# Second attention and quantised gated FFN of a two-layer network, joined into one block

**Profile.** The page is one execution under the profiler, slowest core; times in us unless marked ns, Lnnn a source line. Parts: engine busy times, 40 slices in busy tenths (PEclk is TensorE's granted clock), DMA queues, the critical chain, the costliest instruction groups (busy, mean ns, idle before and its releaser), DMA issues. The chain is left out here.

```text
span 610.7 us, 15681 instructions
## 1 busy us (share of the span) xinstructions
PE 517.1 (85%) x5603; PEld 325.5 (53%) x5604; DVE 477.3 (78%) x1175; ACT 405.0 (66%) x867; POOL 318.0 (52%) x414
## 2 busy tenths in 40 slices
PE   2887999999999987899828899999589999995344
PEld 2343788888888866889613444555323333333103
DVE  2996899999999953758477677777688999956696
ACT  3673999999999983457644455555237888883334
POOL 1630888888888884562104788888433111113002
PEclk9895999999999996999978999999758999997555
DMA  9000000000122110000004300000000000000001
GB/s 228 18 0 1 6 6 9 4 6 15 37 71 66 32 33 2 1 0 3 0 1 62 42 11 17 14 16 16 11 7 12 13 4 2 3 3 0 1 1 69
DMA packets 13697, 12.86 MB, mean 21 GB/s; under 512 B 5099, under 2 KB 11254, under 8 KB 13398
## 3 DMA queue, kind: packets, MB, share of 16 engines
q1 hardware_dynamic: 13622, 11.88, 8.4%
HBM read 7.55 MB, written 1.05 MB: 14 GB/s over the span
## 5 line engine op out<-in xcount | busy, mean ns | idle before, releaser
L473 POOL TENSOR_TENSOR p_lo<-p,p_hi 128x512 f16<-128x512 f32 x128 | 148.0, 1158 | 37.9 <-ACT p L445 33.2
L1377 DVE TENSOR_REDUCE neg_max<-wide 128x2 f32<-128x512 f32 x128 | 84.2, 685 | 5.5 <-PE wide L1281 3.6
L1357 ACT ACTIVATE arena_v<-wide 128x512 f32<-128x512 f32 x128 | 76.3, 599 | 15.7 <-PE wide L1299 12.6
L443 ACT ACTIVATE p_hi<-wide 128x512 f16<-128x512 f32 x128 | 76.4, 597 | 11.9 <-PE wide L392 7.7
L487 DVE TENSOR_REDUCE neg_max<-wide 128x4 f16<-128x1024 f32 x64 | 78.4, 1224 | 5.3 <-PE wide L370 1.1
L1112 ACT ACTIVATE arena_v<-wide 128x256 f32<-128x256 f32 x128 | 49.1, 384 | 49.4 <-PE wide L1077 34.7
L1214 POOL TENSOR_TENSOR mix<-mix,arena_v 128x256 f32<-128x256 f32 x96 | 69.8, 727 | 16.9 <-DVE arena_v L1170 5.4
L445 ACT ACTIVATE p<-wide 128x512 f32<-128x512 f32 x128 | 76.9, 601 | 0.0
L1170 DVE SCALAR_TENSOR_TENSOR arena_v<-arena_v,gate,wide 128x256 f32<-128x256 f32 x128 | 58.6, 478 | 23.0 <-ACT arena_v L1112 18.7
L411 PE MATMUL wide<-arena_v,p_hi 128*128 128x65 f16 x512 | 54.7, 195 | 4.3 <-POOL p_lo L473 4.0
L1281 PE MATMUL wide<-arena_o,arena_v 64*128 64x256 f16 x256 | 54.4, 299 | 2.6 <-PEq L1064 1.3
(11 more groups left out here) (271 smaller groups left out, 1336.0 us busy)
## 6 DMA issues: line engine op xcount, KB each, us to landing
shift_rows<-neg_max_t SPq DMA_DIRECT2D x128, 0.5 KB
arena_v<-in_f_w SPq DMA_DIRECT2D x8, 256.0 KB, 2.9
arena_o<-ctx_halves SPq DMA_DIRECT2D x12, 128.0 KB
arena_v<-arena_o SPq DMA_DIRECT2D x96, 16.0 KB
xres<-in_x SPq DMA_DIRECT2D x1, 1024.0 KB, 8.7
out<-xres SPq DMA_DIRECT2D x4, 256.0 KB, 2.3
arena_o<-in_ctx_t SPq DMA_DIRECT2D x1, 768.0 KB, 5.9
arena_v<-in_ctx_tok SPq DMA_DIRECT2D x4, 192.0 KB, 2.7
```

The costliest lines, as they stand in the source:

```text
L443: nc.scalar.activation(p_hi[:, s % RING, cols], score_bank[s % 2][:, cols], ACT.Exp, scale=SCALE0)
L473: nc.gpsimd.tensor_tensor(p_lo[:, s % RING, cols], p32[:, s % 2, cols], p_hi[:, s % RING, cols], ALU.subtract).then_inc(lo_ready, 1)
L1357: nc.scalar.activation(p1[:, s % RING1, :], score_bank[s % 2][:, :], ACT.Exp, scale=SCALE1).then_inc(p1_ready, 1)
L1377: nc.vector.tensor_reduce(neg_max1[:, g, QT * j:QT * j + QT], max_bank[s % 2][:, :].rearrange("p (q k) -> p q k", q=QT), AX.X, ALU.max, ne ...
```

**Old kernel.**

| what | value |
|---|---|
| median of 3 runs | 611.55 us (610.91 to 612.24) |
| the profiled execution's own time, and its span | 612.46 us, 610.7 us |
| busy: TensorE, VectorE, ScalarE, GpSimd | 517.1, 477.3, 405.0, 318.0 us |
| attention in steady state (500 to 510 us): TensorE, VectorE, ScalarE busy in 10 us | 10.00, 9.68, 8.43 us, granted clock 1.00 |
| FFN (580 to 590 us): the same | 7.27, 9.63, 5.32 us, granted clock 0.50 |
| L487 VectorE, maximum over 128x1024 in the first attention, x64 | mean 1224 ns |
| L1516 GpSimd, power over 128x4 | mean 1067 ns |
| L1524 GpSimd, addition over 128x512 | mean 1418 ns |

**Task.**

```python
xn, xfn = layernorm(x, ln_g, ln_b), layernorm(ctx, tln_g, tln_b)     # second attention, 16 heads of width 8
q, k, v = xn @ q_w + q_b, xfn @ k_w + k_b, xfn @ v_w + v_b
w = softmax(einsum('bthd,bnhd->btnh', q, k) / sqrt(8), axis=2)
x = x + einsum('btnh,bnhd->bthd', w, v)
z = layernorm(x)                                                     # gated FFN, 352 hidden units
xq = fake_quant(z, sigmoid(clip_x) * max(abs(z)) / 127)              # one scale for the whole tensor
h = silu(xq @ wq(w_gate).T) * (xq @ wq(w_up).T)
h = fake_quant(h, sigmoid(clip_down) * max(abs(h)) / 127)            # again one scale for all
x = x + h @ wq(w_down).T                                             # wq: weights quantised by rows
```

**Modification.** Maxima are taken for two units at once, from two PSUM tiles of two banks each. Values and shift lie in the two halves of one bank, with waits that keep their writes and reads apart, and the values have one buffer in place of two. Maxima run 18 units ahead. ScalarE's copies of shift and values come before the exponential of their step. Normalisation for the FFN is done within the attention, batch by batch (on GpSimd for all but the last), with its maximum on VectorE; the weights' transposes and copies also move into the attention's steps. The FFN follows in the same block, with six units of 1024 columns in place of twelve of 512, two of the six multiplied on GpSimd, and roundings shared between VectorE and ScalarE. In the first attention and at the second one's start some semaphores are merged.

```diff
-        score_bank, max_bank, y_bank, shift_bank, yt_bank = banks[0:2], banks[2:4], banks[4:6], banks[6], banks[7]
-        LEAD_MAX, LEAD_SHIFT, LAG_PV, LAG_Y, LAG_YT, LAG_FINISH = 14, 8, 5, 8, 10, 11
+        score_bank, max_bank, y_bank, shift_bank, yt_bank = (banks[0:2], wide[1:3], banks[6][:, 0:S], banks[6][:, S:S + P],
+                                                             banks[7])
+        LEAD_MAX, LEAD_STAGE, LEAD_SHIFT, LAG_PV, LAG_Y, LAG_YT, LAG_FINISH = 18, 8, 9, 5, 8, 10, 11
+        LAG_Z3 = LAG_FINISH + 5
+        CLIPS_AT, WEIGHTS_AT = 57, (36, 40, 48, 52, 56)
+        ON_POOL = (1, 3)
...
                 def values(b, s, k):
                     g = s // 4
                     if k == 0:
-                        wait(pe, y1_read, group(b, s) - 1)
+                        wait(pe, y1_read, group(b, s))
                         pe.wait_ge(staged, b * GT + (g + 1))
                         pe.wait_ge(p1_ready, count(b, s) + 4)
+                    if k == 0:
+                        pe.wait_ge(shift1_read, min(g + 1 + (LEAD_SHIFT + LAG_PV - 2) // 4, U // 4))
...
-                    if (s + LEAD_SHIFT) % 4 == 0 and there(b, s + LEAD_SHIFT):
-                        shift(b, s + LEAD_SHIFT)
                     for k in range(QT):
                         u = s - LAG_PV - 2 * k
                         if u % 4 == 0 and there(b, u):
                             values(b, u, k)
+                    if (s + LEAD_SHIFT) % 4 == 0 and there(b, s + LEAD_SHIFT):
+                        shift(b, s + LEAD_SHIFT)
                     if (s - LAG_YT) % 4 == 0 and there(b, s - LAG_YT):
                         back(b, s - LAG_YT)
+                    if s in WEIGHTS_AT:
+                        weights_back(WEIGHTS_AT.index(s))
+                    u = s - LAG_Z3
+                    if u % H1 == H1 - 4 and there(b, u):
+                        n = u // H1
+                        pe.wait_ge(z3_ready, n * QT + QT)
+                        pe.wait_ge(y1t_read, (s - LAG_YT - 2) // 4 + 1 if n < B - 1 else U // 4)
+                        for q in range(QT):
+                            last = nc.tensor.transpose(yt_bank[:, S + P * q:S + P * q + P], z3[:, n * QT + q, :], ident[:, :])
+                        last.then_inc(z3t_done, 1)
...
                 def max_of(b, s):
...
+                    at = 2 * QT * (pair % 2)
+                    nc.vector.tensor_reduce(neg_max1[:, g, at:at + 2 * QT],
+                                            max_bank[pair % 2][:, :].rearrange("p (h k) -> p h k", h=2 * QT),
                                             AX.X, ALU.max, negate=True).then_inc(max1_read, 1)
...
+                    u = s - LAG_Z3
+                    if u == U - 4:
+                        dve.wait_ge(rs3, B)
+                        for t in range(NT - QT, NT):
+                            nc.vector.tensor_scalar(z3[:, t, :], xres[:, t, :], mv[:, t, 0:1], rstd[:, t:t + 1],
+                                                    ALU.subtract, ALU.mult).then_inc(z3_ready, 1)
...
+                to_grid(0)
+                clamp(0)
+                dve.wait_ge(grid_ready, 1)
+                nc.vector.tensor_scalar(x_q[:, 0:512], chunk(0), MAGIC, None, ALU.subtract).then_inc(xq_first, 1)
+                clamp(1)
+                clamp(2)
+                to_grid(3)
+                clamp(3)
...
+                product(0)
+                top(0)
+                product(2)
+                top(2)
+                top(1)
+                product(4)
+                top(4)
+                product(5)
+                top(3)
+                top(5)
...
+                for m in range(UNITS_H):
+                    clamp_hidden(m)
+                    if m != 2:
+                        off_grid(m)
+                    if m == 2:
+                        nc.vector.tensor_scalar(wd_row[:, :], wd_row[:, :], h_scale[:, 0:1], None, ALU.mult).then_inc(h_chain, 1)
+                for c in range(CH):
+                    scale_out(c)
+                    if c >= 2:
+                        add_out(c)
```

More of the change, by code:

```diff
@@ L1269, in group @@
             return b * GT + s // 4
+        CH = N // 512
+        UNITS_H = 2 * FT
+        at += 1024 + 128 * FT * 2 + FF + 2 * P
+        grid = temp_v(N)
+        gated, up_copy = (arena_o[:, GT * N + N:GT * N + 2 * N].rearrange("p (r n) -> p r n", r=2),
+                          arena_o[:, GT * N + 2 * N:GT * N + 2 * N + 1024])
+        hidden = arena_o[:, 0:FT * N].rearrange("p (i n) -> p i n", i=FT)
+        hidden_q = arena_o[:, FT * N:FT * N + FT * N // 2].bitcast(BF16).rearrange("p (i n) -> p i n", i=FT)
@@ new lines, in cross_ffn_network @@
+        gu_t = sb1("gu_t", [D, 2, FT * P], BF16)
+        wd_t = sb1("wd_t", [P, FT, D], BF16)
+        x_q = zt_halves[:, 0:N].bitcast(BF16)
+        wd_row = sb1("wd_row", [P, D])
+        clips = sb1("clips", [P, 2])
+        clip_sig = sb1("clip_sig", [P, 2])
+        x_max = sb1("x_max", [P, 1])
+        x_all = sb1("x_all", [P, 1])
+        x_scale = sb1("x_scale", [P, 1])
+        x_inv = sb1("x_inv", [P, 1])
+        gu_cols = sb1("gu_cols", [P, 2, FT])
+        h_max = sb1("h_max", [P, UNITS_H])
@@ new lines, in cross_ffn_network @@
+        h_top = sb1("h_top", [P, 1])
+        h_all = sb1("h_all", [P, 1])
+        h_scale = sb1("h_scale", [P, 1])
+        h_inv = sb1("h_inv", [P, 1])
+        y_part = grid.rearrange("p (c t d) -> p c t d", c=CH, t=4)
+        warm = sb1("warm", [P, 2])
+        ld6, wt_done, wt_read, clip_ready, x_chain = (
+            sem(n) for n in ("ld6", "wt_done", "wt_read", "clip_ready", "x_chain"))
+        x_reduced, z3t_done, grid_ready, xq_ready, gu_done, gated_ready, hidden_ready, h_maxed, h_reduced = (
+            sem(n) for n in ("x_reduced", "z3t_done", "grid_ready", "xq_ready", "gu_done", "gated_ready",
+                             "hidden_ready", "h_maxed", "h_reduced"))
@@ new lines, in cross_ffn_network, with place @@
+        on_grid, act_grid, last_out_ready, xq_first, z3t_read, up_read, hidden_pool = (
+            sem(n) for n in ("on_grid", "act_grid", "last_out_ready", "xq_first", "z3t_read", "up_read", "hidden_pool"))
+        h_grid, hq_act, hq_dve, y3_done, y3_read, out_ready, stored, h_chain = (
+            sem(n) for n in ("h_grid", "hq_act", "hq_dve", "y3_done", "y3_read", "out_ready", "stored", "h_chain"))
+        def place(m):
+            return hidden[0:height[m % FT], m % FT, 1024 * (m // FT):1024 * (m // FT) + 1024]
@@ L1279, in maximum @@
                             pe.wait_ge(q_placed[s // H1 % 2], 192 * (s // (2 * H1) + 1))
-                        wait(pe, max1_read, s - 1)
-                    last = nc.tensor.matmul(max_bank[s % 2][:, S * q:S * q + S], q_mix[rows, g, at + P * q:at + P * q + P],
+                        if s % 2 == 0:
+                            wait(pe, max1_read, s // 2 - 1)
+                    at_pair = QT * S * (s % 2) + S * q
+                    last = nc.tensor.matmul(max_bank[s // 2 % 2][:, at_pair:at_pair + S], q_mix[rows, g, at + P * q:at + P * q + P],
                                             k_mask[rows, s % 2, g, at:at + S], start=True, stop=True)
-                    if q == QT - 1:
+                    if q == QT - 1 and s % 2 == 1:
                         last.then_inc(max1_done, 1)
                 def shift(b, s):
-                    pe.wait_ge(max1_read, count(b, s) + 4)
+                    pe.wait_ge(max1_read, s // 2 + 2)
                     wait(pe, shift1_read, group(b, s))
-                    nc.tensor.transpose(shift_bank[0:4 * QT, 0:P], neg_max1[:, (s // 4) % 2, :],
+                    nc.tensor.transpose(shift_bank[0:4 * QT, 0:P], neg_max1[:, (s // 4) % 3, :],
                                         ident[:, :]).then_inc(shift1_done, 1)
@@ L1320, in back @@
                     wait(pe, y1t_read, group(b, s))
+                    wait(pe, z3t_read, (s + LAG_YT - LAG_Z3 + 3) // H1)
+                    wait(pe, wt_read, sum(n < s + LAG_YT for n in WEIGHTS_AT))
                     for q in range(QT):
@@ new lines, in step, with weights_back @@
+                    if u % H1 == H1 - 4 and there(b, u):
[5 more added lines that the diff above has]
+                        last.then_inc(z3t_done, 1)
+                def weights_back(n):
+                    if n == 0:
+                        pe.wait_ge(w6, 38)
+                    pe.wait_ge(y1t_read, (WEIGHTS_AT[n] - LAG_YT - 2) // 4 + 1)
+                    spots = (yt_bank[:, S:S + P], yt_bank[:, S + P:S + 2 * P])
+                    for k in range(2):
+                        if n < 3:
+                            side, i = ((0, 0), (0, 1), (1, 0), (1, 1), (0, 2), (1, 2))[2 * n + k]
+                            p = height[i]
+                            last = nc.tensor.transpose(spots[k][:, 0:p], gu_raw[0:p, side, i, :], ident[0:p, 0:p])
+                        elif n == 3 or k == 0:
+                            i = 2 * (n - 3) + k
```

(196 more changed lines are left out.)

318 lines of the change are left out of this document (89 added, 229 removed).

**Effect.** Run time went up by 5.7%.

The changed kernel takes 645.77 us (median of 4 runs, 642.02 to 649.31), the kernel before 611.69 us on the same chip: ratio 1.0567, 95% interval 1.0532 to 1.0602. It is 34 us slower, where 9 us faster was forecast. The profiled execution (the longest of the four) has a span of 647.6 us against 610.7, at a mean granted clock of 0.874 against 0.901.

What follows compares the result with a forecast made beforehand. TensorE with its ScalarE exchange, at about VectorE's pace, was taken to bound the second attention, and a serial chain the FFN. FFN 12.6 us saved less attention 3.5 us lost gave 9 us: 602.5 us expected, between 596 and 609.

Steps and rivals of the forecast that it cites:

- What binds the attention: Second attention: TensorE, unbroken, and its exchange with ScalarE hold the loop at about VectorE's pace, 0.74 us a head.
- The 1.5 us put down as gain: Second attention: maxima of two heads lighten VectorE by some 0.07 us a head, counted as 1.5 us gained in all.
- The step that failed: Second attention: 24 of 26 transposes and products of weights and normalised tokens give TensorE 5 us; 4 us lost.
- GpSimd's reduction: Start of the FFN: the reduction over partitions, counted within the 4.6 us that remain for the last batch's normalisation.
- The FFN, 12.6 us saved: FFN, a serial chain: 7.8 us saved up to the grid, 3.9 to the hidden maximum, 0.9 after it.
- From the aggregation to the grid: FFN's normalisation: only the last batch's work remains, 4.6 us in place of 12.4, so 7.8 us saved.
- From grid to hidden maximum: FFN: six units of 1024 columns, two on GpSimd, and an earlier start take 19.8 us, not 23.7; 3.9 saved.
- From the hidden maximum to the start of the last addition: FFN's end, 13.4 us before: two engines share the quantisation, but TensorE's last products end late; 0.9 us saved.
- The rival: Second attention: the single bank makes TensorE wait 0.4 us in 32 groups, 13 us, about 615 us; slower given 0.10.
- Four more maxima ahead cost about 1 us: Start of the second attention: four more maxima before the first score cost about 1 us.

**Why the prediction was wrong.**

The main cause of the 34 us: work of the FFN was put at fixed places of TensorE's program, inside a loop in which TensorE was never idle, before its inputs were ready or the bank that it writes was free. The largest part is the transposes of normalised tokens. They made TensorE wait for GpSimd's normalisation six times, 10.4 us in all, and at or just behind two of these waits (near 539 and 573 us) the granted clock fell from 1.00 to 0.50. With these transposes four steps later the kernel took 624.83 us in place of 645.77. A second part is a reduction over partitions that the change runs once on GpSimd inside the attention, as a rehearsal whose value nobody reads: without it, besides, the kernel took 618.67 us. The third is the weights' transposes: with these, besides, behind the attention it took 612.28 us, beside 610.25 for the kernel before on the same chip (612.03 on the chip of the others).

- **What binds the attention: right, as far as a run shows it.** It was said that TensorE and its exchange with ScalarE hold the loop, so that cheaper maxima bring little. With paired maxima and the shared bank alone the kernel took 611.92 us beside 612.03. So VectorE doesn't hold it. The 1.5 us put down as gain weren't there (interval of the ratio 0.9985 to 1.0041).
- **The step that failed: new transposes on TensorE as 5 us of busy time, of which part fills gaps, so 4 us lost.** The attention lost 42.5 us from its first group to its last. The busy time was nearer (the sixteen tokens' transposes take 4.5 us and the weights' 2.4, low clock included); the waits in front of them weren't priced. The chain from a batch's last addition over VectorE's statistics and three operations of GpSimd to the transposes could have been set beside the steps allowed for it. Nor did the sum hold a price for the clock: seven groups at the end took 29.9 us at mostly 0.50, and 17.1 us at 1.00 with the tokens' transposes moved.
- **GpSimd's reduction: not priced.** In the chain of before it shows as 1.24 us of wait and 0.39 us of work, and the 4.6 us put down for the FFN's normalisation leave room for no more. The rehearsal inside the attention, which the prediction doesn't name, takes GpSimd away for 13.75 us and holds one group for 10.1 us in place of 3.05; without it alone the kernel took 640.89 us. In the FFN 4.84 us of such a wait came onto the path. The kernel before already showed it, as 5.6 us of idle time ahead of its first reduction, most of it hidden behind VectorE.
- **The FFN, 12.6 us saved: mostly right.** After the last group's reciprocal the span is 9.55 us shorter. From the aggregation to the grid 8.3 us pass (602.16 to 610.46), where 4.6 were forecast: the exposed wait for the reduction is the difference. From grid to hidden maximum it was forecast at 19.8 us and is 19.0 (610.46 to 629.5). From the hidden maximum to the start of the last addition 14.6 us pass (629.34 to 643.94), more than the 13.4 of before, where 0.9 us was to be saved; the last addition itself is then shorter, 0.69 us in place of 1.67.
- **The rival, TensorE waiting 0.4 us in each group for the single bank of values and shift: wrong as a mechanism.** With pairing and shared bank alone TensorE waits once for that bank, 0.5 us, and the groups keep their pace (90.2 us from first to last, as before). That its 615 us lay on the right side doesn't speak for it.
- **Four more maxima ahead cost about 1 us:** 1.15 us (from GpSimd's first staging in the block to the first group's reciprocal, 20.98 us before and 22.13 after). The other 2.8 us of the first group's delay arise ahead of the attention and aren't explained here; with the same code there, the first group's reciprocal came at 467.99 us in the kernel after and at 462.54 with the tokens' transposes moved.

What stays open is how the 20.9 us of the tokens' transposes divide between waits and clock: moving them took away both, and no run held the clock while keeping the waits. With all three parts mended, too, the attention takes 99.75 us from first group to last, 9.6 more than with the pairing and shared bank alone. The trace of that kernel puts 4.2 us of this to waits of the tokens' transposes for VectorE, which reads the bank they share with the outputs; the rest was not isolated.

**What to carry to other kernels.**

Work moved into the program of an engine that is never idle costs its busy time and the lateness of its inputs: count the steps that its producers need, on each engine they pass, and place it behind that. Look in the old trace for idle time that was hidden ("issue" ahead of a GpSimd reduction) before the work that hides it is taken away. And a TensorE wait in a loop is priced together with the fall of the clock that may follow it.

**What the runs showed of the hardware.**

A reduction over partitions on GpSimd waits 5.6 to 6.1 us for its first use after other operations, also when it had been used before with other operations between: 5.87 us at 469 us and 6.14 us again at 603 us in the changed kernel. Two MODIFY_POOL_CONFIG instructions stand ahead of each such wait, and two more ahead of the way back to other operations. When two reductions follow each other with nothing between, as in the kernel before, no such instruction stands between them, and the second starts 0.09 us after its input. The first ordinary operation after the reduction inside the attention came 7.50 us later.

During a wait of TensorE that ended at 540 us, and just behind one of 2.19 us that ended at 572 us, the granted clock fell to 0.50. After the first it was back at 1.00 from 548 us. After the second it stayed at 0.50 from 576 to 596 us, though the records, whose ends are modelled, show TensorE busy throughout (4.00 of 4.00 us in each stretch of 4 us). At a wait just as long, which ended at 557 us, it didn't fall (1.00 from 556 to 564 us). So a wait of this length can bring the fall and need not, and what decides it is not shown here. The Trainium skill, TensorE: Matmul & The Clock Gate, in the section on HAM oscillation, tells of waits between bursts of matmuls that throw the clock back, so that the next burst starts slow. The waits that ended at 540 and 572 us agree (1.00 before, 0.50 after), the one at 557 us doesn't.
